# Expert results scattered to the rows of their nodes, and read back as plain tiles

## The chip, the cores and the metric

The program runs on one core of one Trainium2 chip. The metric is the device time of one execution in microseconds (us); lower is better. The engines are PE (matrix multiply), DVE (vector), ACT (activation), POOL (GpSimd, which also issues the indirect DMAs) and SP (which issues the plain DMAs). They run side by side and wait for each other by semaphores; a DMA runs on 16 shared DMA engines and raises a semaphore when it has landed.

## The reference

A graph network of four layers on 3125 nodes of 256 numbers. Each layer has a graph part over 50000 edges and then a mixture of experts, in which every node goes to its best one or two experts:

```
x = x + gnn_l(layernorm(x), src, dst, edge_weight)          # l = 0..3
x = x + ffn_l(layernorm(x))                                 # a mixture of experts
# L0: 16 experts, the best 2, weighted by a softmax of the 2, relu, hidden 512, then a layernorm
# L1:  8 experts, the best 2, unweighted, gelu, hidden 512
# L2:  8 experts, the best 2, weighted by the softmax, gelu, hidden 512
# L3: 32 experts, the best 1, unweighted, relu inside and behind, hidden 64
# one expert:  y = act(x @ w1[e] + b1[e]) @ w2[e] + b2[e]
```

The change touches only the four mixtures of experts.

## The kernel before

The 3125 nodes are padded to 3200, which is 25 tiles of 128 rows (NT = 25, NPAD = 3200). `K.x`, `K.xn` and `K.agg` keep them on the chip. `K.table` is a copy in HBM of the normed rows, 1 KB each.

`moe` runs one mixture of experts in three stages, each with a barrier of all engines behind it.

**`route`** finds for each node its one or two experts. `place` gives every pair of a node and a pick a slot: the slots are sorted by expert, and each expert's slots are padded to whole chunks of 128. There are 65, 57, 57 and 56 chunks in the layers L0 to L3. `items_of_slots` turns this round with matmuls: `r.idx` says for each slot which node it holds. A slot that holds none gets node 0. `r.slots` says for each node and pick which slot it has.

**`routed_ffn`** runs over the chunks. One turn handles several chunks at different steps, and the order on each engine is fixed by the program:

- SP loads the weights of chunk i (w1, then w2, 512 KB each in L0 to L2 and 64 KB each in L3) into a ring of four when chunk i-4 is summed, and stores the finished chunk i-4 to `K.slot_rows` as a plain block of 128 KB (L1527).
- POOL copies one column of indices (L1538) and gathers the 128 rows of chunk i from `K.table` by an indirect DMA (L1540) into a ring of four. It waits only until PE has transposed chunk i-4.
- PE transposes chunk i (L1553, waits for the gather), multiplies chunk i-1 by w1 (L1564, waits for its weights), and multiplies chunk i-2 by w2 and adds b2 (L1579, L1581). It does this in that order, so nothing overtakes the transposes of chunk i.
- ACT applies the activation. DVE copies the transposed rows out of PSUM (L1625) and then the result of chunk i-2 into a ring of four, `yr` (L1633, or L1631 with the relu of L3). The semaphore behind that copy is `written`.

**`combine`** reads the results back. For each of the 25 tiles POOL gathers 128 rows of `K.slot_rows` per pick (L1656, a ring of four tiles), and DVE adds them to the node rows, weighted (L1672) or not (L1670). That is 50 gathers in L0, L1 and L2 and 25 in L3.

Of the kernel before, what the change touches and what calls it, by code (L numbers as in the profile page):

```python
# [16 lines left out]
FP = mybir.dt.float32  # L17
BF = mybir.dt.bfloat16
I32 = mybir.dt.int32
# [31 lines left out]
BIG = float(2.0 ** 99)  # L51
BLOCKS = P // HEADS
# [89 lines left out]
class Routing:  # L142
# [3 lines left out]
    def __init__(self, st, picks, experts, weighted):  # L146
        self.chunks = token_chunks(picks, experts)
        self.bin = st.sb("bin", [1, self.chunks], I32)
        self.idx = st.sb("idx", [P, self.chunks], I32)
        self.slots = [st.sb(f"slots{p}", [P, NT], I32) for p in range(picks)]  # L150
        self.weights = [st.sb(f"weight{p}", [P, NT]) for p in range(picks)] if weighted else None


class Core:


    def __init__(self, nc, st):
        self.iota = st.sb("iota", [P, PIECES])
        self.ident = st.sb("ident", [P, P])
        self.ident_bf = st.sb("ident_bf", [P, P], BF)  # L160
        self.ones = st.sb("ones", [P, P])
        self.before = st.sb("before", [P, P])
# [5 lines left out]
        self.slot_rows = nc.dram_tensor("slot_rows", (token_chunks(2, 16) * P, D), FP, kind="Internal").ap()  # L168
# [133 lines left out]
def place(nc, K, total, picks, parts, bins, cols, slots, chunk_bin):  # L302
# [5 lines left out]
    with stage(nc) as st:  # L308
# [11 lines left out]
        with nc.Block() as block:  # L320

            @block.tensor
            def _(pe):
                pe.wait_ge(rows, 1)
                count_products(nc, K, st_bufs, parts, bins).then_inc(counted, 1)
                count_bins(nc, K, pe, past, compared)

            @block.vector
            def _(dve):
                link = linker(dve, chain)  # L330
                V = nc.vector
# [3 lines left out]
                for mask, row, slot in picks:  # L335
# [7 lines left out]
                    if slot is not None:  # L343
                        link(V.tensor_copy(slot, posi[:, :]))
                    V.tensor_scalar(lane[:, :], posi[:, :], P - 1, None, ALU.bitwise_and)
                    link(V.tensor_scalar(chunk[:, :], posi[:, :], 7, None, ALU.logical_shift_right))
                    if slot is None:
                        link(V.scalar_tensor_tensor(row, lane[:, :], float(slots), chunk[:, :], ALU.mult, ALU.add))
                    else:
                        V.tensor_copy(row[0], lane[:, :])  # L350
                        link(V.tensor_copy(row[1], chunk[:, :]))
                chunk_bins(nc, K, dve, link, ce, ends, past, compared, chunk_bin)
# [27 lines left out]
def items_of_slots(nc, K, lane, chunk, item, out):  # L380


    n, chunks = lane.shape[1], out.shape[1]
    cols = item.shape[1]
    group = 5
    with stage(nc) as st:
        lanes = st.sb("lanes", [P, n, P])
        at = st.sb("at", [P, n, chunks])
        made, summed, done = st.sem("made"), st.sem("summed"), st.sem("done")
        with nc.Block() as block:  # L390

            @block.vector
            def _(dve):
                for a in range(0, n, group):
# [3 lines left out]
                    for c in range(a, a + group):  # L398
                        last = nc.vector.tensor_scalar(at[:, c, :], K.iota[:, 0:chunks], chunk[:, c:c + 1],
                                                       item[:, c % cols:c % cols + 1], ALU.is_equal, ALU.mult)  # L400
# [1082 lines left out]
def routed_ffn(nc, K, r, w1, b1, w2, b2, func, relu_out):  # L1483
# [6 lines left out]
    R = 4  # L1490
    with stage(nc) as st:
# [8 lines left out]
        idxr = st.sb("idxr", [P, R], I32)  # L1500
# [8 lines left out]
        biased, staged, passed, turned, copied, hidden, acted, summed, written = (  # L1509
            st.sem(x) for x in ("biased", "staged", "passed", "turned", "copied", "hidden", "acted", "summed", "written"))  # L1510
# [128 lines left out]
def combine(nc, K, slots, weights, first, dst):  # L1639

    picks = len(slots)
    R = 4
    with stage(nc) as st:
        rows = st.sb("rows", [P, R * picks, D])
        gathered = [st.sem(f"gathered{j}") for j in range(R)]
        added = st.sem("added")
        with nc.Block() as block:  # L1647

            @block.gpsimd
            def _(pool):  # L1650
                for t in range(NT):
                    j = t % R
                    if t >= R:
                        pool.wait_ge(added, picks * (t - R + 1))
                    for p in range(picks):
                        nc.gpsimd.indirect_dma_start(rows[:, j * picks + p, :], None, K.slot_rows,  # L1656
                                                     bass.IndirectOffsetOnAxis(ap=slots[p][:, t:t + 1], axis=0))\
                            .then_inc(gathered[j], 16)

            @block.vector  # L1660
            def _(dve):
                def step(t, j, k):
                    dve.wait_ge(gathered[j], 16 * picks * (k + 1))
                    for p in range(picks):
                        row = rows[:, j * picks + p, :]
# [5 lines left out]
                        else:  # L1671
                            ins = nc.vector.scalar_tensor_tensor(tile_of(dst, t), row, weights[p][:, bass.ds(t, 1)],  # L1672
                                                                 tile_of(onto, t), ALU.mult, ALU.add)
                        ins.then_inc(added, 1)

                steps(dve, NT, R, 0, step)


def route(nc, K, r, gate, experts, picks, mode):
# [3 lines left out]
    with stage(nc) as big:  # L1683
# [4 lines left out]
        token = big.sb("token", [P, NT])  # L1688
# [3 lines left out]
        with stage(nc) as st:  # L1692
# [9 lines left out]
            with nc.Block() as block:  # L1702
# [15 lines left out]
                def _(dve):  # L1718
# [3 lines left out]
                    link(V.tensor_copy(token[:, :], found_i[:, :]))  # L1722
# [33 lines left out]
        place(nc, K, total[:, :], [(masks[p][:, :], (lane[:, part[p]], chunk[:, part[p]]), r.slots[p][:, :])  # L1756
                                   for p in range(picks)], P, experts, NT, r.chunks, r.bin[:, 0:r.chunks])
        items_of_slots(nc, K, lane[:, :], chunk[:, :], token[:, :], r.idx[:, 0:r.chunks])


def moe(nc, K, gate, w1, b1, w2, b2, picks, mode, func, relu_out=False, after=None):
    experts = w1.shape[0]
    with stage(nc) as st:
# [3 lines left out]
        if after is None:  # L1767
            combine(nc, K, r.slots, r.weights, K.x, K.x)
        else:
            combine(nc, K, r.slots, r.weights, K.xn, K.agg)  # L1770
# [724 lines left out]
```

## Time and profile before

| | us |
|---|---|
| median of 3 runs | 7273.42 (7272.43 to 7277.8) |
| the profiled execution | 7274.26 |
| its span in the trace | 7272.5 |

| busy in the span | us | share |
|---|---|---|
| PE | 5194.4 | 71% |
| DVE | 2883.7 | 40% |
| POOL | 2272.3 | 31% |
| ACT | 1151.5 | 16% |

The shares are averages over some forty stages that have different limits. What a change in the mixtures of experts is worth is read from those stages alone. A row of a timeline gives the start in us, the time in us, the engine, the line, the operation, what is written and read, how many instructions are merged in the row, and in square brackets how long the engine was idle before and what ended that. PEclk is the granted clock of PE: 1.00 is 2.4 GHz, 0.50 is 1.2 GHz.

### The profile page before, as it was taken

How to read it: one execution, taken by the hardware profiler on the slowest of the kernel's cores; microseconds unless marked ns; L12 is line 12 of the kernel's file. 1: busy time of each engine (PE TensorE's matmuls, PEld its weight loads, DVE VectorE, ACT ScalarE, POOL GpSimd, SP SyncE). 2: the span in 40 equal slices, each digit the busy share in tenths (PEclk: the TensorE clock that was granted, in tenths of full speed). 3: DMA queues.
4: the chain of work that ended last, by engine and by line, in shares of the span. 5: the costliest groups of instructions: out<-in, count | busy, mean ns of one | idle time of the engine just before them, and what ended most of it. 6: DMA issues, size and time to landing. Idle time of an engine off the chain costs nothing. (4 is left out here: it accounts for less than half of the span.)

```text
span 7272.5 us, 90469 instructions
## 1 busy us (share of the span) xinstructions
PE 5194.4 (71%) x22163; PEld 3355.2 (46%) x22212; DVE 2883.7 (40%) x6141; ACT 1151.5 (16%) x2799; POOL 2272.3 (31%) x2586
## 2 busy tenths in 40 slices
PE   5428077797956979377747676657779498989967
PEld 4314055445742568243435433345768344444443
DVE  4455177404122041456567455576341202010152
ACT  2302044101210022111100211100222101001020
POOL 2753500171235502267712077712002300000013
PEclk9999999997978979688879889889879798999955
DMA  0000022241963339289946199945019441424224
GB/s 14 2 1 2 25 90 90 113 155 44 303 203 131 109 98 320 78 261 305 306 135 201 57 301 303 290 133 169 14 47 317 147 146 50 170 68 152 86 54 123
DMA packets 565625, 1019.91 MB, mean 140 GB/s; under 512 B 118046, under 2 KB 376201, under 8 KB 563529
## 3 DMA queue, kind: packets, MB, share of 16 engines
q1 hardware_dynamic: 435288, 744.39, 30.3%
q0 software_dynamic: 111328, 273.18, 12.4%
q10 hardware_dynamic: 18832, 0.17, 0.2%
q8 instruction: 89, 1.46, 0.1%
q14 instruction: 88, 0.71, 0.0%
HBM read 802.59 MB, written 214.82 MB: 140 GB/s over the span
## 5 line engine op out<-in xcount | busy, mean ns | idle before, releaser
L1118 PE MATMUL banks<-ring,xn 128*128 128x512 f32 (+1 forms) x3500 | 1359.6, 551 | 174.6 <-DMA ring<-adjacency 174.6
L1118 PEld LDWEIGHTS banks<-ring,xn 128*128 128x128 f32 x3500 | 629.4, 192 | 892.7 <-issue 716.3
L961 POOL DMA_INDIRECT rows<-pairs,idxr x832 | 814.7, 979 | 239.1 <-issue 216.8
L1850 PE MATMUL banks<-agg,hotT 128*128 x1664 | 644.2, 496 | 211.5 <-issue 203.3
L373 POOL DMA_INDIRECT dst_table<-nodes_pay,nodes_row x392 | 378.7, 966 | 754.7 <-DVEq L1086 586.4
L373 POOL DMA_INDIRECT bin_table<-bins_pay,bins_row x392 | 458.2, 1169 | 428.0 <-DVE nodes_row L745 151.7
L1706 POOL IOTA found_i<- 128x25 int32 x4 | 0.6, 151 | 1767.5 <-ACTq L1702 1347.0
L1850 PEld LDWEIGHTS banks<-agg,hotT 128*128 128x128 f32 x1664 | 311.7, 228 | 493.4 <-issue 484.6
L2102 PE MATMUL banks<-msg,hot 128*128 128x264 f32 x1664 | 429.1, 402 | 131.6 <-issue 99.7
L1025 PE MATMUL banks<-spans,lanes 128*128 128x256 f32 x1440 | 359.1, 393 | 205.8 <-issue 73.7
L1823 DVE TENSOR_TENSOR prod<-banks,rows 128x512 f32<-128x512 f32 x416 | 267.9, 686 | 428.6 <-DMA rows<-pairs,idxr 302.1
L2102 PEld LDWEIGHTS banks<-msg,hot 128*128 128x128 f32 x1664 | 302.9, 192 | 257.5 <-issue 215.0
L1564 PE MATMUL banks<-xT,w1r 128*128 128x128 f32 (+1 forms) x3088 | 418.1, 289 | 0.8 <-issue 0.3
L1579 PE MATMUL banks<-w2r,hT 128*128 128x256 f32 (+1 forms) x1544 | 409.3, 405 | 8.8 <-ACT hT L1600 8.8
L1025 PEld LDWEIGHTS banks<-spans,lanes 128*128 128x128 f32 x1440 | 260.1, 190 | 305.7 <-issue 277.2
L2295 DVE TENSOR_SCALAR yT<-banks,bs 128x512 f32<-128x512 f32 (+1 forms) x42 | 27.2, 688 | 913.4 <-PE banks L2276 913.4
L1564 PEld LDWEIGHTS banks<-xT,w1r 128*128 128x128 f32 (+1 forms) x3088 | 379.3, 196 | 21.3 <-issue 20.8
L1777 DVE TENSOR_TENSOR hot<-iota,by_dst_pay 128x512 f32<-128x512 f32 x416 | 286.0, 688 | 168.0 <-PE banks L2102 160.8
L1600 ACT ACTIVATE hT<-banks,b1T 128x128 f32<-128x128 f32 (+1 forms) x772 | 224.8, 368 | 785.6 <-PE banks L1564 720.7
L2085 POOL COPY msg<-scores 128x32 f32 (+1 forms) x208 | 154.3, 743 | 557.8 <-PE banks L2102 395.8
L1336 PE MATMUL banks<-w,xT 128*128 128x256 f32 (+4 forms) x1100 | 311.2, 415 | 5.7 <-DMA w<-in_L_gnn_Wv 3.3
L1633 DVE COPY yr<-banks 128x256 f32<-128x256 f32 x179 | 76.1, 425 | 600.1 <-PE banks L1581 600.1
(353 smaller groups left out, 6962.3 us busy)
## 6 DMA issues: line engine op xcount, KB each, us to landing
ring<-adjacency SPq DMA_DIRECT2D x150, 1280.0 KB
spill<-rows SPq DMA_DIRECT2D x208, 512.0 KB
rows<-spill SPq DMA_DIRECT2D x208, 512.0 KB
w1r<-in_L_ffn_W SPq DMA_DIRECT2D x114, 512.0 KB
w2r<-in_L_ffn_W SPq DMA_DIRECT2D x114, 512.0 KB
adjacency<-strips SPq DMA_DIRECT2D x13, 3200.0 KB
w1r<-in_L_ffn_w SPq DMA_DIRECT2D x65, 512.0 KB
w2r<-in_L_ffn_w SPq DMA_DIRECT2D x65, 512.0 KB
```

The source lines that it names most:

```text
L373: self.nc.gpsimd.indirect_dma_start(self.table, bass.IndirectOffsetOnAxis(ap=self.row[:, c:c + 1], axis=0), self.pay[:, c * W:(c + 1) * W] ...
L961: nc.gpsimd.indirect_dma_start(rows[:, row, :], None, table, bass.IndirectOffsetOnAxis(ap=idxr[:, at + g:at + g + 1], axis=0))\
L1025: nc.tensor.matmul(K.banks[:, bass.ds((v % 16) * SPAN_S, SPAN_S)], lanes[:, j, q, :], spans[:, j, q, :], start=False, stop=True, skip_grou ...
L1118: last = nc.tensor.matmul(K.ps[2 * (g % 2) + o][:, 0:wd], x[:, t * D + o * P:t * D + (o + 1) * P], ring[:, n % R, 0:wd // cols, q * SPAN_S ...
L1336: last = nc.tensor.matmul(bank, xT[:, 1 - j, s * P:(s + 1) * P], w[:, s, at:at + o[0]], start=(s == 0), stop=(s == nsrc * KD - 1))
L1564: last = nc.tensor.matmul(K.ps[2 + jj % 2][0:hm, h * P:(h + 1) * P], w1r[:, jj, s, h * hm:(h + 1) * hm], xT[:, jj % 2, s * P:(s + 1) * P], ...
L1579: nc.tensor.matmul(bank, hT[:, jj % 2, h * P:(h + 1) * P], w2r[:, jj, h, :], start=(h == 0), stop=False)
L1600: last = nc.scalar.activation(hT[:, j % 2, h * P:(h + 1) * P], K.ps[2 + j % 2][0:hm, h * P:(h + 1) * P], func, bias=b1T[:, bass.ds(e * nh ...
L1777: return nc.vector.tensor_tensor(hot, K.iota[:, 0:P].unsqueeze(1).broadcast_to([P, GS, P]), at.unsqueeze(2).broadcast_to([P, GS, P]), ALU. ...
L1823: last = nc.vector.tensor_tensor(prod[:, jj % 2, hh * 2 * D:(hh + 1) * 2 * D].rearrange("p (c d) -> p c d", d=D), K.ps[2 + 2 * (jj % 2) + ...
L1850: last = nc.tensor.matmul(K.ps[2 + 2 * (jj % 2) + g // 2][:, g % 2 * D:(g % 2 + 1) * D], hotT[:, jj % 2, g * P:(g + 1) * P], tile_of(q, t) ...
L2102: nc.tensor.matmul(K.banks[:, bass.ds((v % BANKS) * 512, W)], hot[:, j % 2, g, :], msg[:, j % 2, g, :], start=False, stop=True, skip_group ...
```

## The change

Results are put in HBM in the order of the nodes. `K.home_rows` has one row at 0, then 3200 rows for the first picks, 3200 rows for the second picks, and behind them (from `SPARE`) one spare row for each slot. `r.home` says for each slot its row: 1 + node for a first pick, 1 + 3200 + node for a second one, and a spare row of its own for a slot that holds no node. `items_of_slots` finds both `r.home` and `r.idx` (six DVE operations on 128 x 56 to 65 numbers behind the matmuls, where one stood). `r.slots` and its copy in `place` go.

In `routed_ffn` SP no longer stores. POOL scatters each finished chunk by an indirect DMA from `yr`, three turns behind the gathers: in turn i it gathers chunk i and then waits until chunk i-3 is written and scatters it. Its loop is written out, and it takes its indices from `r.idx` and `r.home` directly, without the copy. At the end POOL waits for the scatters, which SP did for the stores.

In `combine` SP loads five tiles per DMA (640 KB, rows of 1 KB) into two buffers per pick; POOL does nothing. DVE's operations are the same, and its loop is written out.

```
@@ items_of_slots
                 dve.wait_ge(summed, 1)
-                nc.vector.tensor_copy(out, K.ps[0][:, 0:chunks]).then_inc(done, 1)
+                dve.wait_ge(numbered, 1)
+                link(V.tensor_copy(own[:, :], own_i[:, :]))
+                link(V.scalar_tensor_tensor(spare[:, :], K.ps[0][:, 0:chunks], 0.0, own[:, :], ALU.is_equal, ALU.mult))
+                V.tensor_tensor(home, K.ps[0][:, 0:chunks], spare[:, :], ALU.add)
+                link(V.tensor_scalar(second[:, :], K.ps[0][:, 0:chunks], float(NPAD), -float(NPAD), ALU.is_gt, ALU.mult))
+                link(V.scalar_tensor_tensor(row[:, :], K.ps[0][:, 0:chunks], -1.0, second[:, :], ALU.add, ALU.add))
+                V.tensor_scalar(idx, row[:, :], 0.0, None, ALU.max).then_inc(done, 1)
...
@@ routed_ffn
+    LAG = 3
...
             @block.sync
-                    if runs(i - R, n):
-                        sp.wait_ge(written, i - R + 1)
-                        sp.dma_start(tile_rows(K.slot_rows, i - R), yr[:, j, :]).then_inc(stored[j], 16)
-
-                steps(sp, n, R, R, step)
-                for j in range(R):
-                    sp.wait_ge(stored[j], 16 * ((n + R - 1 - j) // R))
+
+                steps(sp, n, R, 0, step)
...
             @block.gpsimd
-                def step(i, j, k):
-                    if runs(i, n):
-                        wait_count(pool, turned, i - R + 1)
-                        nc.gpsimd.tensor_copy(idxr[:, j:j + 1], r.idx[:, bass.ds(i, 1)]).then_inc(staged, 1)
-                        wait_staged(pool, staged, i + 1, passed)
-                        nc.gpsimd.indirect_dma_start(rows[:, j, :], None, K.table,
-                                                     bass.IndirectOffsetOnAxis(ap=idxr[:, j:j + 1], axis=0))\
-                            .then_inc(gathered[j], 16)
-                steps(pool, n, R, 0, step)
+                for i in range(n + LAG):
+                    if i < n:
+                        if i >= R:
+                            pool.wait_ge(turned, i - R + 1)
+                        nc.gpsimd.indirect_dma_start(rows[:, i % R, :], None, K.table,
+                                                     bass.IndirectOffsetOnAxis(ap=r.idx[:, i:i + 1], axis=0))\
+                            .then_inc(gathered[i % R], 16)
+                    if i >= LAG:
+                        c = i - LAG
+                        pool.wait_ge(written, c + 1)
+                        nc.gpsimd.indirect_dma_start(K.home_rows, bass.IndirectOffsetOnAxis(ap=r.home[:, c:c + 1], axis=0),
+                                                     yr[:, c % R, :], None).then_inc(stored[c % R], 16)
+                for j in range(R):
+                    pool.wait_ge(stored[j], 16 * ((n + R - 1 - j) // R))
...
@@ combine
-                        nc.gpsimd.indirect_dma_start(rows[:, j * picks + p, :], None, K.slot_rows,
-                                                     bass.IndirectOffsetOnAxis(ap=slots[p][:, t:t + 1], axis=0))\
-                            .then_inc(gathered[j], 16)
+            @block.sync
+            def _(sp):
+                for g in range(NT // G):
+                    if g >= 2:
+                        sp.wait_ge(added, picks * G * (g - 1))
                     for p in range(picks):
+                        at = 1 + p * NPAD + g * G * P
+                        sp.dma_start(rows[:, g % 2 * picks + p, :, :],
+                                     K.home_rows[at:at + G * P, :].rearrange("(t p) d -> p t d", p=P))\
+                            .then_inc(loaded[g % 2], 16)
```

## Rows read from the trace of the kernel before

**Rows 1.** Busy time by stretch: L0's and L3's expert turns, then the four combines.

```profile
core 0: us, PE busy (x) PEld busy (x) DVE busy (x) ACT busy (x) POOL busy (x), PEclk, DMA share, GB/s
1845.00:2097.00 252.00, 251.33 (x1651) 213.30 (x1651) 48.18 (x123) 69.84 (x244) 66.11 (x114) 1.00 0.97 314
...
7051.00:7217.00 166.00, 166.00 (x478) 84.79 (x477) 44.99 (x106) 19.24 (x53) 57.48 (x99) 0.50 0.46 123
2106.60:2173.90 67.30, 0.00 (x0) 0.00 (x0) 24.21 (x50) 0.00 (x0) 49.45 (x50) 0.51 0.33 98
2926.90:2992.40 65.50, 0.00 (x0) 0.00 (x0) 21.25 (x50) 0.00 (x0) 47.79 (x50) 0.50 0.35 100
5685.60:5752.10 66.50, 0.00 (x0) 0.00 (x0) 24.21 (x50) 0.00 (x0) 48.62 (x50) 0.50 0.34 99
7225.10:7258.40 33.30, 0.00 (x0) 0.00 (x0) 10.64 (x25) 0.00 (x0) 23.69 (x25) 0.50 0.34 98
```

**Rows 2.** Who waited for whom in L0's expert turns: PE's only wait for a DMA.

```profile
PE banks L1564 <- DMA w2r<-in_L_ffn_w: 0.2, 1, 0.2
```

**Rows 3.** Timeline of one turn of L0's experts.

```profile
1952.31 0.44 PE L1553 MATMUL banks<-ident,rows 128*128 128x128 f32 x2
1952.41 0.42 DVE L1633 COPY yr<-banks 128x256 f32<-128x256 f32 x1 [3.30 <-PE banks L1581]
...
1952.56 0.38 SPq L1523 DMA_DIRECT2D w1r<-in_L_ffn_w  x1
...
1953.04 0.41 SPq L1524 DMA_DIRECT2D w2r<-in_L_ffn_w  x1
...
1953.90 0.98 POOL L1540 DMA_INDIRECT rows<-table,idxr  x1 [0.81 <-POOL idxr L1538]
...
1956.40 0.44 PE L1553 MATMUL banks<-ident,rows 128*128 128x128 f32 x2
```

**Rows 4.** Timeline of L0's combine: gathers of POOL and additions of DVE.

```profile
2107.89 0.94 POOL L1656 DMA_INDIRECT rows<-slot_rows,slots  x1 [0.30 <-issue]
...
2110.63 0.48 DVE L1672 SCALAR_TENSOR_TENSOR agg<-rows,weight,xn 128x256 f32<-128x256 f32 x1 [7.29 <-DMA rows<-slot_rows,slots]
2111.15 0.48 DVE L1672 SCALAR_TENSOR_TENSOR agg<-rows,weight,agg 128x256 f32<-128x256 f32 x1
...
2120.91 0.48 DVE L1672 SCALAR_TENSOR_TENSOR agg<-rows,weight,xn 128x256 f32 x1 [1.66 <-DMA rows<-slot_rows,slots]
...
2121.67 1.15 POOL L1656 DMA_INDIRECT rows<-slot_rows,slots  x1 [0.30 <-DVE agg L1672]
```

**Rows 5.** Groups of instructions on POOL: a scatter of 128 rows.

```profile
L373 POOL DMA_INDIRECT dst_table<-nodes_pay,nodes_row x392 | 378.7, 966 | 754.7 <-DVEq L1086 586.4 <-issue 118.3 <-POOLq L129 49.7
```

**Rows 6.** Timeline at the start of L2's experts: a small load, and the second gather.

```profile
5435.97 0.37 SPq L1517 DMA_DIRECT2D b2s<-in_L_ffn_b  x1
...
5437.54 0.28 DVE L1614 CAST b2p<-b2s 8x256 bf16<-8x256 f32 x1 [1.32 <-DMA b2s<-in_L_ffn_b]
...
5439.14 1.06 POOL L1540 DMA_INDIRECT rows<-table,idxr  x1 [0.82 <-POOL idxr L1538]
...
5445.24 0.29 PEld L1553 LDWEIGHTS banks<-ident,rows 128*128 128x128 f32 x2 [2.41 <-DMA rows<-table,idxr]
```

**Rows 7.** DMA traffic in L0's expert turns, 1850 to 2080.

```profile
DMA packets 55087, 72.90 MB, mean 317 GB/s; under 512 B 3565, under 2 KB 39046, under 8 KB 55084
```

**Rows 8.** Timeline of one turn of L3's experts.

```profile
7145.18 0.69 PE L1553 MATMUL banks<-ident,rows 128*128 128x128 f32 x2
7145.40 0.42 DVE L1631 TENSOR_SCALAR yr<-banks 128x256 f32<-128x256 f32 x1 [2.11 <-PE banks L1581]
...
7148.31 0.69 PE L1553 MATMUL banks<-ident,rows 128*128 128x128 f32 x2
```

**Rows 9.** Timeline at the end of L1's routing: one small DVE operation.

```profile
2676.67 0.22 DVE L403 CAST idx<-banks 128x57 int32<-128x57 f32 x1 [5.20 <-PE banks L410]
```

**Rows 10.** Busy time by stretch: a graph stage in which PE waits often.

```profile
950.00:1350.00 400.00, 288.27 (x1161) 208.30 (x1160) 287.63 (x725) 159.12 (x298) 0.00 (x0) 1.00 0.21 90
```

More of the change, by code:

```diff
@@ L51 @@
 BIG = float(2.0 ** 99)
+SPARE = 1 + 2 * NPAD
 BLOCKS = P // HEADS
@@ L149, in __init__ @@
         self.idx = st.sb("idx", [P, self.chunks], I32)
-        self.slots = [st.sb(f"slots{p}", [P, NT], I32) for p in range(picks)]
+        self.home = st.sb("home", [P, self.chunks], I32)
         self.weights = [st.sb(f"weight{p}", [P, NT]) for p in range(picks)] if weighted else None
@@ L334, in _ @@
                 link(V.tensor_scalar(base[:, :], base[:, :], -1.0, None, ALU.add))
-                for mask, row, slot in picks:
+                for mask, lanes, chunks in picks:
                     m3 = mask.rearrange("p (b c) -> p b c", c=cols)
@@ L342, in _ @@
                     link(V.tensor_copy(posi[:, :], pos[:, :]))
-                    if slot is not None:
-                        link(V.tensor_copy(slot, posi[:, :]))
                     V.tensor_scalar(lane[:, :], posi[:, :], P - 1, None, ALU.bitwise_and)
                     link(V.tensor_scalar(chunk[:, :], posi[:, :], 7, None, ALU.logical_shift_right))
[L347 to L351, printed above, removed]
+                    V.tensor_copy(lanes, lane[:, :])
+                    link(V.tensor_copy(chunks, chunk[:, :]))
                 chunk_bins(nc, K, dve, link, ce, ends, past, compared, chunk_bin)
@@ L377, in whole, with items_of_slots @@
                 pool.wait_ge(self.landed[h], 16 * sent[h])
-def items_of_slots(nc, K, lane, chunk, item, out):
-    n, chunks = lane.shape[1], out.shape[1]
-    cols = item.shape[1]
+def items_of_slots(nc, K, lane, chunk, item, home, idx):
+    n, chunks = lane.shape[1], home.shape[1]
     group = 5
@@ L388, in items_of_slots, with _ @@
         at = st.sb("at", [P, n, chunks])
+        row, second, own, spare = (st.sb(x, [P, chunks]) for x in ("row", "second", "own", "spare"))
+        own_i = st.sb("own_i", [P, chunks], I32)
+        chain, numbered = st.sem("chain"), st.sem("numbered")
         made, summed, done = st.sem("made"), st.sem("summed"), st.sem("done")
         with nc.Block() as block:
+            @block.gpsimd
+            def _(pool):
+                nc.gpsimd.iota(own_i[:, :], pattern=[[P, chunks]], base=SPARE, channel_multiplier=1).then_inc(numbered, 1)
             @block.vector
@@ L1508, in routed_ffn @@
         b2_loaded, split, chain, spread = (st.sem(x) for x in ("b2_loaded", "split", "chain", "spread"))
-        biased, staged, passed, turned, copied, hidden, acted, summed, written = (
-            st.sem(x) for x in ("biased", "staged", "passed", "turned", "copied", "hidden", "acted", "summed", "written"))
+        biased, turned, copied, hidden, acted, summed, written = (
+            st.sem(x) for x in ("biased", "turned", "copied", "hidden", "acted", "summed", "written"))
         w1v = w1.rearrange("e (k p) h -> p e k h", p=P)
@@ L1636, in _, with combine @@
                 steps(dve, n, 2 * R, 2, step)
-def combine(nc, K, slots, weights, first, dst):
-    picks = len(slots)
-    R = 4
+def combine(nc, K, picks, weights, first, dst):
+    G = 5
     with stage(nc) as st:
-        rows = st.sb("rows", [P, R * picks, D])
-        gathered = [st.sem(f"gathered{j}") for j in range(R)]
+        rows = st.sb("rows", [P, 2 * picks, G, D])
+        loaded = [st.sem(f"loaded{j}") for j in range(2)]
         added = st.sem("added")
         with nc.Block() as block:
[L1649 to L1654, printed above, removed]
+            @block.sync
[3 more added lines that the diff above has]
+                        sp.wait_ge(added, picks * G * (g - 1))
                     for p in range(picks):
-                        nc.gpsimd.indirect_dma_start(rows[:, j * picks + p, :], None, K.slot_rows,
-                                                     bass.IndirectOffsetOnAxis(ap=slots[p][:, t:t + 1], axis=0))\
-                            .then_inc(gathered[j], 16)
+                        at = 1 + p * NPAD + g * G * P
+                        sp.dma_start(rows[:, g % 2 * picks + p, :, :],
+                                     K.home_rows[at:at + G * P, :].rearrange("(t p) d -> p t d", p=P))\
+                            .then_inc(loaded[g % 2], 16)
             @block.vector
             def _(dve):
-                def step(t, j, k):
-                    dve.wait_ge(gathered[j], 16 * picks * (k + 1))
+                for t in range(NT):
+                    g = t // G
+                    if t % G == 0:
+                        dve.wait_ge(loaded[g % 2], 16 * picks * (g // 2 + 1))
                     for p in range(picks):
-                        row = rows[:, j * picks + p, :]
+                        row = rows[:, g % 2 * picks + p, t % G, :]
                         onto = first if p == 0 else dst
@@ L1721, in _ @@
                     dve.wait_ge(numbered, 1)
-                    link(V.tensor_copy(token[:, :], found_i[:, :]))
+                    for p in range(picks):
+                        V.tensor_scalar(token[:, p * NT:(p + 1) * NT], found_i[:, :], float(1 + p * NPAD), None, ALU.add)
                     if mode == "top_of_softmax":
@@ L1755, in route @@
         part = [slice(p * NT, (p + 1) * NT) for p in range(picks)]
-        place(nc, K, total[:, :], [(masks[p][:, :], (lane[:, part[p]], chunk[:, part[p]]), r.slots[p][:, :])
+        place(nc, K, total[:, :], [(masks[p][:, :], lane[:, part[p]], chunk[:, part[p]])
                                    for p in range(picks)], P, experts, NT, r.chunks, r.bin[:, 0:r.chunks])
-        items_of_slots(nc, K, lane[:, :], chunk[:, :], token[:, :], r.idx[:, 0:r.chunks])
+        items_of_slots(nc, K, lane[:, :], chunk[:, :], token[:, :], r.home[:, :], r.idx[:, :])
 def moe(nc, K, gate, w1, b1, w2, b2, picks, mode, func, relu_out=False, after=None):
@@ L1767, in moe @@
         if after is None:
-            combine(nc, K, r.slots, r.weights, K.x, K.x)
+            combine(nc, K, picks, r.weights, K.x, K.x)
         else:
-            combine(nc, K, r.slots, r.weights, K.xn, K.agg)
+            combine(nc, K, picks, r.weights, K.xn, K.agg)
             layer_norm(nc, K, K.agg, K.agg, affine=after, residual=True)
```

12 lines of the change are left out of this document (6 added, 6 removed).

## The prediction

> **What bounds the kernel now.** I read busy time by stretch first, because the whole span hides the four mixtures of experts. In the expert turns of L0 PE is busy for 251.3 of 252.0 us at the granted clock 1.00, and in L3 for 166.0 of 166.0 us at 0.50 [rows 1]; the stretches of L1 and L2 read like L0's. The waits agree: PE waited 0.2 us for a DMA in 252 us [rows 2]. So PE sets the pace there. One turn takes 1956.40 - 1952.31 = 4.1 us in L0 to L2 [rows 3] and 7148.31 - 7145.18 = 3.13 us in L3 [rows 8]. POOL and SP have slack: the gather of a chunk is issued four turns ahead and SP's store holds up nobody. The DMA engines have little slack in L0 to L2 (share 0.97) and much in L3 (0.46) [rows 1].
>
> In the combines it is the other way round: PE does nothing, DVE works 24.2 of 67.3 us, POOL 49.5 [rows 1]. One gather costs POOL 0.94 us and a gap of 0.30 us before the next [rows 4], and 50 x 1.25 = 62.5 us plus the start make up the 67.3. POOL's issuing is the bound; DVE waits for gathers. The four combines last 67.3 + 65.5 + 66.5 + 33.3 = 232.6 us [rows 1], with nothing beside them.
>
> **The change part by part.**
>
> *Combine, removed and added.* The 175 gathers go; ten plain loads of 640 KB (five in L3) come. Their rate is bounded by [rows 7]: 317 GB/s in a mix of 1 KB and 2 KB rows. Two loads, one per pick, are 1.31 MB: 4.2 us. From issue to use a small plain load takes 0.4 + 1.2 us (issued at 5435.97 in 0.37 us, used by DVE at 5437.54 [rows 6]). So the first five tiles are there at 5.8 us. DVE needs 10 x 0.52 = 5.2 us for them (2110.63 to 2111.15 per operation [rows 4]), 10 x 0.46 in L1 and 5 x 0.46 in L3 (21.25 / 50 = 0.42 busy [rows 1] and the same gap). There are two buffers, so group g is loaded when DVE has done group g-2. L0: groups 0 and 1 end at 11.0 and 16.2; group 2 lands at 16.8 and ends at 22.0, group 3 ends at 27.2, group 4 lands at 27.8 and ends at 33.0. By the same steps L1 takes 30.8, L2 33.0, L3 18.0: together 115, a gain of **118 us**. At 200 GB/s (6.6 us for a pair) it would be 92; with the loads all hidden behind DVE's first five tiles 120.
>
> *Experts, what goes.* The index copy and the loop's bookkeeping on POOL (0.81 us of waiting per chunk [rows 3]) and SP's store: all of it lies beside PE's work, so it gains nothing in steady state.
>
> *Experts, the new wait.* This is the heart of it. POOL's program becomes: gather j-1, wait until chunk j-4 is written, scatter it, gather j. Behind the new wait stands the next gather, and PE's transposes of chunk j wait for that, and everything else of PE behind them, since PE works in order. Chunk j-4 is written at the end of PE's turn j-2. The gather that was issued four turns ahead now has only turn j-1 to land in. What must fit into it, from the end of turn j-2 (1952.31 [rows 3]):
>
> - DVE's copy to `yr` ends at 1952.83: 0.52 us [rows 3].
> - POOL wakes: from DVE's end at 2121.39 to 2121.67, 0.28 us, and the woken instruction took 1.15 instead of 0.95 us [rows 4].
> - The scatter: 0.97 us [rows 5], to 1.15 when woken; gap 0.30; the gather 0.95 us [rows 4]. So the gather is out at 3.0 to 3.2 us; I take 3.1.
> - It lands. Idle engines: 2108.83 to 2110.63, 1.80 us [rows 4]. With weights queued: 5440.20 to 5445.24, 5.04 us [rows 6].
>
> For the landing in L0 to L2 I choose between the two by what is queued. SP issues w1 and w2 of the next chunk 0.25 and 0.73 us into the turn [rows 3], ahead of the scatter and the gather; 1.05 MB at 317 GB/s take 3.3 us, from about 0.25 + 0.38 + 1.2 = 1.8 to 5.1 us. In [rows 6] two chunks' weights, 2.1 MB, were issued before that gather; at 317 GB/s they take 6.6 us, and the gather landed about when these would have. So it is served behind weights issued before it: 5.1, and 0.4 us each for gather and scatter (131 KB): 5.5 to 5.9, taken as **5.8 us** after the end of turn j-2.
>
> A turn takes T, and turn j cannot begin before the end of turn j-2 plus this latency. Two turns then take T + latency, so the mean turn is (4.1 + 5.8) / 2 = 4.95 us: 0.85 more. The first four chunks of a layer are gathered without the wait, which leaves 61 + 53 + 53 = 167 chunks: **+142 us**. Bounds: idle landing, 3.0 + 1.8 = 4.8, gives 4.45 and +59; half of the next chunk's weights getting ahead as well (another 1.65 us: about 7.1) gives 5.6 and +250. Not below +59: even the idle sum exceeds 4.1.
>
> L3: yr is done at 0.64 us [rows 8], then the same steps, 3.2 us; its weights are small and the DMA engines half idle [rows 1], so landing 1.80: 5.0 us. (3.13 + 5.0) / 2 = 4.07, 0.94 more, 52 chunks: **+49 us** (4.8: +43; 6.0: +75).
>
> *Small terms.* Routing: five more linked DVE operations of 0.22 us [rows 9] with some 0.08 us between, less one copy per pick: +1 per layer. End of a stage: a scatter is 1.1 us later than SP's store. Start: the first gather is a copy earlier, -1. Sum +1 per layer, **+4** (0 to 8).
>
> *PE's clock.* PE's gaps could cost it the 2.4 GHz level. In the graph stage from 950 to 1350 us PE is busy 288 of 400 us and the clock stays 1.00 [rows 10]; the new turns keep it busy 4.1 / 4.95 = 83%. Cost nothing; otherwise see the rivals.
>
> **Sum**: -118 + 142 + 49 + 4 = +77 us. The profiled execution took 7274.26 us for a span of 7272.5, 0.8 above the median of 7273.42; the difference is applied to the median: **7350 us**.
>
> **The rivals.**
>
> 1. *The gather is served promptly.* If the DMA engines alternate between POOL's queue and SP's, it lands some 2.1 us after its issue: latency 5.2, turn 4.65, +92 in L0 to L2, in all -118 + 92 + 49 + 4 = +27: **7300** (7255 to 7325). For it: 1.80 in the combine; longer turns take the DMA engines off saturation (1.31 MB in 4.95 us). Against it: the 5.04 us. The Trainium skill states such a rule (DMA: Bandwidth & Descriptors, section Queues, rings and completion order): each DMA engine goes round the queues it has work for, packet by packet, so POOL's gather would wait for one packet only; the 5.04 us of this trace speak against it.
> 2. *The wait is hidden, faster.* If the written chunk came early enough for the latency to stay within a turn, the combine's gain would stand alone: -118 + 4, **7160**. It decides at a latency of 4.1 us (3.13 in L3); the fixed steps alone are 3.0 and an idle landing 1.8, which speaks against it. Break-even for the whole kernel lies at (118 - 49 - 4) / 167 x 2 + 4.1 = 4.9 us, near the idle sum: rival 1's lower end is a small gain.
> 3. *The next weights get ahead, too*: latency 7.1, **+185, 7458** with the rest as forecast.
> 4. *PE falls to 1.2 GHz.* The same matmuls at half the clock: turns of about 8 us, (8.0 - 4.95) x 167 = 510 on top, **7860**. It would have to stay there although PE then has no gaps. [rows 10] speak against it.
>
> **How the numbers follow.** Forecast 0.55 (its own range 7310 to 7410), rival 1 0.28, rival 2 0.05, rival 3 0.09, rival 4 0.03. The low bounds together (-120 + 59 + 43) give 7255, the high ones (-92 + 250 + 75 + 8) 7514; all four dear ends at once are left out: 7255 to 7490. About 0.2%, 14.5 us, is what a measurement of this kernel can tell from no change. Faster: rival 2 and a fifth of rival 1, 0.11. Within: nearly half of rival 1, 0.13. Slower: 0.76.
>
> **What would show it.** In the changed profile PE's transposes should wait for the gather in every second turn of all four layers, and the groups should show a DMA as PE's releaser; the turn's mean should be 4.95 us and 4.07. POOL should wait on DVE's copy to yr ahead of each scatter. The combines should last about 33 us and 18 with DVE over 70% busy. It is wrong if PE stays without waits (rival 2), if the turns are near 4.5 (rival 1), or if the loads in the combine come at far below 300 GB/s.

## The result and the profile after

The changed kernel takes 7497.41 us (median, 7487.34 to 7515.33), the kernel before 7273.15 in the same comparison: a ratio of 1.031 (95% interval 1.030 to 1.032), **224 us slower**. The forecast was 7350 with a range of 7255 to 7490: the sign was right, the size was not. The profiled execution took 7490.35 us for a span of 7488.4, 216 us above that of before.

The busy time by stretch of the changed kernel, the expert turns of L0, L1, L2 and L3 (busy us and count of each engine, granted clock, DMA share, GB/s):

```profile
1850.00:2180.00 330.00, 254.62 (x1570) 213.19 (x1569) 48.94 (x116) 66.79 (x235) 114.11 (x116) 0.96 0.71 230
2770.00:3050.00 280.00, 214.99 (x1311) 181.28 (x1310) 39.89 (x96) 55.22 (x194) 96.13 (x98) 0.95 0.71 228
5580.00:5850.00 270.00, 208.17 (x1302) 174.69 (x1303) 40.66 (x97) 54.92 (x192) 95.06 (x97) 0.97 0.72 234
7210.00:7430.00 220.00, 160.89 (x456) 80.72 (x454) 42.55 (x101) 18.50 (x51) 99.70 (x102) 0.50 0.33 91
```

PE was busy all the time in these stretches [rows 1]; now it is busy 77% of the time in L0, L1 and L2 and 73% in L3. The DMA share fell from 0.97 to 0.71 with it, so it is no longer the DMA engines' mean rate that is short; what PE waits for comes next. Two further things show: the clock of L0 to L2 is no longer 1.00 but 0.95 to 0.97, and POOL is busier by the scatters and still two thirds idle.

Who waited for whom in L0's turns (1850 to 2180; us in total, times, longest), the answer to [rows 2]:

```profile
PE banks L1562 <- DMA rows<-table,idx: 75.1, 47, 2.7
```

PE's transposes of a chunk wait for its gather, 47 times for 58 chunks, where PE waited 0.2 us before. The groups of instructions count it for the whole kernel (busy us, mean ns of one, then the idle time before and what ended it). First the kernel before, then the changed one:

```profile
L1564 PE MATMUL banks<-xT,w1r 128*128 128x128 f32 (+1 forms) x3088 | 418.1, 289 | 0.8 <-issue 0.3 <-DMA w2r<-in_L_ffn_w 0.2
L1579 PE MATMUL banks<-w2r,hT 128*128 128x256 f32 (+1 forms) x1544 | 409.3, 405 | 8.8 <-ACT hT L1600 8.8
...
L1553 PE MATMUL banks<-ident,rows 128*128 128x128 f32 x470 | 118.9, 341 | 36.4 <-DMA rows<-table,idxr 36.4
```

```profile
L1550 POOL DMA_INDIRECT home_rows<-yr,home x235 | 233.9, 995 | 761.3 <-DVE yr L1642 635.9
L1573 PE MATMUL banks<-xT,w1r 128*128 128x128 f32 (+1 forms) x3088 | 439.9, 299 | 1.3 <-DMA w2r<-in_L_ffn_w 1.3
...
L1588 PE MATMUL banks<-w2r,hT 128*128 128x256 f32 (+1 forms) x1544 | 423.3, 416 | 8.1 <-ACT hT L1609 7.2
...
L1562 PE MATMUL banks<-ident,rows 128*128 128x128 f32 x470 | 118.9, 341 | 317.6 <-DMA rows<-table,idx 317.1
```

The transposes waited 317.6 us where they waited 36.4 us in the kernel before: **+281**. The multiplications by w1 and w2 took 439.9 and 423.3 us where they took 418.1 and 409.3: **+36**, the same instructions at a lower clock. POOL's scatters wait for DVE's copy to `yr`, as the change has it. From the start of its first transposes to that of its last the expert turns of the four layers take 367.8, 317.9, 308.9 and 233.8 us, before 272.3, 229.0, 229.1 and 170.6: +327 us together. The mean turn, without the first eight of a layer, is 5.67, 5.70 and 5.51 us in L0 to L2 (4.1 before) and 4.36 in L3 (3.13 before).

One stalled turn in the timeline of L0, against [rows 3]:

```profile
1959.40 0.28 PE L1590 MATMUL banks<-b2r,ones 3*128 x1
1959.71 0.42 DVE L1642 COPY yr<-banks 128x256 f32<-128x256 f32 x1 [3.30 <-PE banks L1590]
...
1959.82 0.43 PE L1562 MATMUL banks<-ident,rows 128*128 128x128 f32 x2
1959.84 0.37 SPq L1533 DMA_DIRECT2D w1r<-in_L_ffn_w  x1
1960.31 0.42 SPq L1534 DMA_DIRECT2D w2r<-in_L_ffn_w  x1
...
1960.42 0.99 POOL L1550 DMA_INDIRECT home_rows<-yr,home  x1 [4.49 <-DVE yr L1642]
1961.71 0.97 POOL L1544 DMA_INDIRECT rows<-table,idx  x1 [0.30 <-issue]
1963.75 0.28 PE L1590 MATMUL banks<-b2r,ones 3*128 x1
1964.19 0.37 SPq L1533 DMA_DIRECT2D w1r<-in_L_ffn_w  x1
...
1966.77 0.44 PE L1562 MATMUL banks<-ident,rows 128*128 128x128 f32 x2 [2.74 <-DMA rows<-table,idx]
```

The turn ends at 1959.68. `yr` is there at 1960.13, the scatter starts at 1960.42 and holds POOL for 0.99 us, the gather follows after 0.30 us and is out at 1962.68, 3.0 us after the end of the turn: the steps of the prediction, one by one. Then it takes until 1966.77, another 4.1 us, before PE has the rows. PE's next turn ends at 1964.03, and PE stands still for 2.74 us.

The four combines, against the last four lines of [rows 1]:

```profile
2203.30:2236.50 33.20, 0.00 (x0) 0.00 (x0) 22.38 (x50) 0.00 (x0) 0.00 (x0) 0.50 0.61 197
3079.80:3110.10 30.30, 0.00 (x0) 0.00 (x0) 19.37 (x50) 0.00 (x0) 0.00 (x0) 0.50 0.64 216
5876.80:5909.50 32.70, 0.00 (x0) 0.00 (x0) 22.30 (x50) 0.00 (x0) 0.00 (x0) 0.50 0.60 201
7456.30:7474.80 18.50, 0.00 (x0) 0.00 (x0) 8.82 (x25) 0.00 (x0) 0.00 (x0) 0.50 0.58 177
```

They last 114.7 us together instead of 232.6: a gain of 118 us. So the change brings what it was priced at in the combine, and it loses 327 us ahead of it. What lies outside the expert turns and the combines grew by 7 us in the profiled execution (216 - 327 + 118).

### The profile page after: what moved, and what is told of

Same layout as the page of the kernel before. It is cut to its first block and busy times, and to the rows that moved or that the text cites. A ratio compares the mean times of both kernels' runs of the same rounds, so it can differ in the third digit from the quotient of the medians.

```text
span 7488.4 us, 88481 instructions
## 1 busy us (share of the span) xinstructions
PE 5239.5 (70%) x22163; PEld 3387.6 (45%) x22212; DVE 2887.3 (39%) x6157; ACT 1151.5 (15%) x2799; POOL 2289.6 (31%) x2415
## 5 line engine op out<-in xcount | busy, mean ns | idle before, releaser
L1550 POOL DMA_INDIRECT home_rows<-yr,home x235 | 233.9, 995 | 761.3 <-DVE yr L1642 635.9
L1573 PE MATMUL banks<-xT,w1r 128*128 128x128 f32 (+1 forms) x3088 | 439.9, 299 | 1.3 <-DMA w2r<-in_L_ffn_w 1.3
L1588 PE MATMUL banks<-w2r,hT 128*128 128x256 f32 (+1 forms) x1544 | 423.3, 416 | 8.1 <-ACT hT L1609 7.2
L1573 PEld LDWEIGHTS banks<-xT,w1r 128*128 128x128 f32 (+1 forms) x3088 | 395.9, 203 | 23.1 <-issue 18.4
L1562 PE MATMUL banks<-ident,rows 128*128 128x128 f32 x470 | 118.9, 341 | 317.6 <-DMA rows<-table,idx 317.1
L1588 PEld LDWEIGHTS banks<-w2r,hT 128*128 128x128 f32 (+1 forms) x1544 | 299.5, 208 | 59.3 <-issue 25.7
```

The costliest lines, as they stand in the source:

```text
L1550: nc.gpsimd.indirect_dma_start(K.home_rows, bass.IndirectOffsetOnAxis(ap=r.home[:, c:c + 1], axis=0), yr[:, c % R, :], None).then_inc(stor ...
L1573: last = nc.tensor.matmul(K.ps[2 + jj % 2][0:hm, h * P:(h + 1) * P], w1r[:, jj, s, h * hm:(h + 1) * hm], xT[:, jj % 2, s * P:(s + 1) * P], ...
L1588: nc.tensor.matmul(bank, hT[:, jj % 2, h * P:(h + 1) * P], w2r[:, jj, h, :], start=(h == 0), stop=False)
```

## The experiments

**Theory A:** the stall comes from the place of the wait in POOL's order. Gather j stands behind the scatter of chunk j-4, so it cannot be issued before the end of turn j-2 and has one turn to land in; with a latency above T the mean turn is (T + latency) / 2. **Rival B:** the scatters' traffic is what is slow, wherever the wait stands. Within A, two accounts of the late landing: **A1**, the gather is served behind the weights issued ahead of it, and **A2**, it is late for another reason (POOL's own queue with the scatter ahead, or sharing whatever the order).

### The scatter six chunks behind

```diff
-    LAG = 3
+    LAG = 6
```

> One number is changed: the scatter of chunk c stands behind gather c+6 instead of c+3, so that gather j waits for chunk j-7, written five turns earlier, and no longer for chunk j-4. All bytes, all DMAs and all waits stay. Theory A (the position of the wait in POOL's order makes the stall): PE waits for no gather, the turns are 4.1 us and 3.13 again, and the combine's gain is left alone: before's 7273 - 118, and some 2 us per layer for the later end of the experts: 7155 to 7170 us, faster than both kernels. Rival B (the scatters' traffic on the DMA engines, not the order, is what is slow): the turns stay at 4.4 us or more, 7210 to 7500 us.

Measured: 7163.32 us (7162.14 to 7172.0), ratio to before 0.986 (0.984 to 0.987). The stretches of L0, L1 and L3:

```profile
1850.00:2090.00 240.00, 237.44 (x1561) 201.59 (x1561) 44.85 (x115) 66.43 (x232) 111.82 (x114) 1.00 0.95 315
2680.00:2880.00 200.00, 199.97 (x1318) 170.05 (x1317) 38.30 (x98) 56.03 (x196) 93.52 (x96) 1.00 0.96 319
...
6950.00:7100.00 150.00, 150.00 (x432) 76.72 (x432) 40.73 (x96) 17.25 (x48) 93.70 (x96) 0.50 0.46 125
```

PE is busy 99% of the time or more again, its clock in L0 to L2 is 1.00, with every scatter still there. The turn is 4.10 us (4.15 in L0) and 3.13. The kernel is faster than both others, as Theory A had it. One number in POOL's order decides about 334 us. Rival B falls: the scatters' traffic at a DMA share of 0.96 costs PE nothing as long as the gathers are early. What is left, 7163 - 7273 = -110, is the combine's -118 and a rest of +8; the forecast put it down to 2 us per layer for the later end of the experts, and the section on the prediction shows that these ends cost more and that time was gained elsewhere.

### The scatter four chunks behind

```diff
-    LAG = 3
+    LAG = 4
```

> The scatter of chunk c stands behind gather c+4 instead of c+3: the gather has two turns (8.2 us) of slack instead of one. The changed kernel's mean turn of 5.6 us implies a latency of 2 x 5.6 - 4.1 = 7.1 us from the end of a turn to the landing of the gather behind the scatter. Theory A: 7.1 us fit into 8.2, so nothing stalls: 7155 to 7180 us, within 10 us of the run with six. If the latency is longer in part of the turns, 9 us and more, a third of what is over is left per turn: (8.2 + 9) / 3 = 5.7 is no turn, so the mean would be at most (8.2 + 9 + 4.1 - 4.1) / 4 = 4.3: +35 us. Rival B (traffic, not order): as the changed kernel, 7400 to 7500 us.

Measured: 7168.91 us (7165.81 to 7169.8), ratio 0.986 (0.984 to 0.988). The turns are 4.17, 4.16 and 4.15 in L0 to L2, against 4.15, 4.10 and 4.10 with six. Two turns of slack, 8.2 us, cover the latency of 6.75 us but for 13 turns of L0 to L2, 7 us in all; the 5.6 us between the two runs are about the size of what single runs of one kernel differ by.

### The scatter two chunks behind

```diff
-    LAG = 3
+    LAG = 2
```

> The scatter of chunk c stands behind gather c+2: gather j waits for chunk j-3, which is written at the end of turn j-1, so it has no turn left to land in. Theory A: the mean turn is T + latency = 4.1 + 6.75 = 10.85 us in L0 to L2 and 3.13 + 5.4 = 8.5 us in L3: 7497 + 167 x (10.85 - 5.63) + 52 x (8.5 - 4.35) = 8585 us (8450 to 8700) at the full clock. If PE's clock falls to 1.2 GHz in the gaps (it is busy 38% of such a turn), the matmuls of a turn take up to 4 us longer in L0 to L2: 8590 + 167 x 4 = 9250 us. If the stall did not follow the slack: nowhere near, under 8200 us.

Measured: 8999.49 us (8998.04 to 9007.25), ratio 1.238, between the two numbers given. The timeline of L0 and a stretch of it:

```profile
2000.03 0.99 POOL L1550 DMA_INDIRECT home_rows<-yr,home  x1 [11.49 <-DVE yr L1642]
2001.33 0.97 POOL L1544 DMA_INDIRECT rows<-table,idx  x1 [0.30 <-issue]
2005.76 0.69 PE L1562 MATMUL banks<-ident,rows 128*128 128x128 f32 x2 [6.57 <-DMA rows<-table,idx]
2006.24 3.62 PE L1573 MATMUL banks<-xT,w1r 128*128 128x128 f32 x16
2009.65 2.96 PE L1588 MATMUL banks<-w2r,hT 128*128 128x256 f32 x8
2012.54 0.28 PE L1590 MATMUL banks<-b2r,ones 3*128 x1
```

```profile
1900.00:2500.00 600.00, 300.03 (x1224) 260.86 (x1223) 38.21 (x90) 52.70 (x184) 88.31 (x90) 0.65 0.31 98
8500.00:8900.00 400.00, 152.14 (x430) 76.32 (x430) 40.24 (x96) 17.41 (x48) 92.04 (x94) 0.50 0.17 47
```

Every turn stalls, by 6.65 us in the mean in L0 to L2. With no turn of slack the stall is the latency itself, the time from the end of a turn to the next transposes. In the stalled turns of the changed kernel it is 6.75 us in the mean, which agrees. The turn is 13.3 us and not 10.85, because the work in it is longer: sixteen multiplications by w1 take 3.62 us where they take 1.95 at the full clock, and the granted clock of the stretch is 0.65. In the turn shown the granted clock is 0.50 from 2001.55, within the gap, to 2011.79, and 1.00 from there to the end of the turn at 2012.82: PE works at 1.2 GHz after the gap and comes back to 2.4 GHz late in the turn. The same multiplications in a turn of the kernel before, at 1.00:

```profile
1952.58 1.95 PE L1564 MATMUL banks<-xT,w1r 128*128 128x128 f32 x16
```

L3, where PE is at 1.2 GHz anyway, has no such term: 8.56 us, with 3.13 + 5.4 = 8.5 expected.

### No reload of the weights

```diff
-                steps(sp, n, R, 0, step)
+                for i in range(R):
+                    step(i, i, 0)
...
-                        pe.wait_ge(fetched[jj], 32 * ((k if j else k - 1) + 1))
+                        pe.wait_ge(fetched[jj], 32)
```

> The changed kernel, but SP loads weights for the first four chunks of a layer only, and PE multiplies all later chunks by these: what is left out is the reloading of the experts' weights, and with it 1.05 MB per chunk of DMA traffic in L0 to L2. Theory A1 (gather behind weights): with nothing queued ahead but the scatter the gather lands some 1.8 to 2.2 us after its issue, latency 4.9 to 5.3, mean turn 4.5 to 4.7: 7497 - 167 x 1.05 = 7320 us (7300 to 7350). Rival A2 (POOL's own queue, the scatter ahead, is what is slow): latency 6.5 or more, turn 5.3 or more, 7440 to 7500 us. L3, where the weights are small, should move by under 15 us by either.

Measured: 7311.04 us (7309.55 to 7311.39), ratio 1.006 (1.004 to 1.007). DMA issues in L0's turns (count, then KB and the median us from issue to landing where the view has them), of the changed kernel first and then of this one:

```profile
w1r<-in_L_ffn_w SPq DMA_DIRECT2D x58, 512.0 KB
w2r<-in_L_ffn_w SPq DMA_DIRECT2D x58, 512.0 KB
home_rows<-yr,home POOLq DMA_INDIRECT x58
rows<-table,idx POOLq DMA_INDIRECT x58, 4.7
```

```profile
rows<-table,idx POOLq DMA_INDIRECT x58, 2.8
```

Without the weights in front the gather takes 2.8 us from issue to landing instead of 4.7. The scatter ahead of it in POOL's queue is still there, so POOL's own queue is not what made it late. The turns are 4.68, 4.61 and 4.64 us, in pairs of 4.1 and 5.0: with 2.8 - 0.97 = 1.8 us for the landing and some 0.2 to PE's start, the latency is 3.1 + 2.0 = 5.1 and (4.1 + 5.1) / 2 = 4.6. L3 stays at 4.28 us (4.36 in the changed kernel). A1 holds; A2 falls for the scatter, not yet for sharing.

For sharing, the trace's records of single DMA packets decide as far as they go. Without the reload the first 4 KB packet of POOL's queue starts 1.56 us after the scatter's start in L0 (eight of ten: 1.56 to 1.57). In the run with the scatter two chunks behind, where every turn stalls alike, it starts after 3.6 us (3.5 to 3.7). In the two us between, the 16 DMA engines are busy all the time with packets of the weights, some 530 of them, and start none of POOL's. So in these turns the scatter, and the gather behind it, come after the weights and do not share with them. That the scatter was ready for the engines after 1.56 us in that run too is inferred: the records show packets, not requests.

### POOL waits, SP stores

```diff
-                        nc.gpsimd.indirect_dma_start(K.home_rows, bass.IndirectOffsetOnAxis(ap=r.home[:, c:c + 1], axis=0),
-                                                     yr[:, c % R, :], None).then_inc(stored[c % R], 16)
...
+                    if runs(i - R, n):
+                        sp.wait_ge(written, i - R + 1)
+                        sp.dma_start(K.home_rows[bass.ds((i - R) * P + 1, P), :], yr[:, j, :]).then_inc(stored[j], 16)
```

> The changed kernel with POOL's wait for the written chunk kept, but without the scatter behind it: SP stores the chunk as a plain block (what is left out is the placing of the rows by node, so that the combine adds rows of other nodes). It prices the scatter's own 1.27 us on POOL (0.97 and a gap of 0.30) on the way to the gather. Theory A3 (the price adds: the gather lands a fixed time after its issue): latency 6.75 - 1.3 = 5.45 us in L0 to L2, mean turn down by 0.65, L3 by 0.6: 7497 - 167 x 0.65 - 52 x 0.6 = 7357 us (7330 to 7385). Rival A1' (the landing is pinned to the end of the weights, so an earlier issue only waits longer): latency 6.3, turn down by 0.2 in L0 to L2: 7497 - 33 - 31 = 7433 us (7410 to 7460).

Measured: 7464.63 us (7458.7 to 7470.65), ratio 1.027 (1.025 to 1.028), above the ranges of both theories. DMA issues in L0's turns:

```profile
w1r<-in_L_ffn_w SPq DMA_DIRECT2D x57, 512.0 KB, 4.5
w2r<-in_L_ffn_w SPq DMA_DIRECT2D x57, 512.0 KB, 5.4
home_rows<-yr SPq DMA_DIRECT2D x57, 128.0 KB
rows<-table,idx POOLq DMA_INDIRECT x57, 6.0
```

The gather is issued 1.3 us earlier and takes 6.0 us instead of 4.7: it lands when it did. The latency is 6.85 us (6.75 with the scatter), and the turns are 5.80, 5.72 and 5.77. In L0 to L2 the scatter's 1.27 us on POOL cost nothing at all; the landing is pinned to the end of the weights, whose second half takes 5.4 us from its issue. The run takes away POOL's time, but perhaps not the bytes in front of the gather: SP's store, 128 KB like the scatter, is issued behind the weights while POOL still sends the gather (in one turn of L0 at 2003.06, the gather from 2002.51 to 2003.46). In L3, with 64 KB of weights, the price adds as A3 has it: 3.75 us instead of 4.36, so 1.2 us of latency, and its turns take 202.6 us instead of 233.8, 31 us less. L0 to L2 take 20 us more together in the profiled execution; the rest of its gain, 13 us, lies outside the turns. A3 is right in L3 alone, A1' in L0 to L2, where even its 33 us did not come.

### The weights behind POOL's program

```diff
                         wait_count(sp, summed, i - R + 1)
+                        wait_count(sp, issued, i - R + 1)
...
                             .then_inc(gathered[i % R], 16)
+                        if i >= R:
+                            pool.sem_inc(issued, 1)
```

> The changed kernel, with one more wait on SP: the weights of chunk j (j of 4 or more) are issued only when POOL has issued gather j, some 3.1 us after the end of turn j-2 instead of 0.25 us after it. All bytes stay, and the weights keep over 4 us until PE wants them. Theory A1 (the gather lands late because it is served behind the weights that SP issued ahead of it): the latency falls from 7.1 to 5.0 to 5.4 us, the mean turn in L0 to L2 from 5.6 to 4.6 to 4.75, and the time to 7497 - 167 x 0.95 = 7340 us (7315 to 7370). Rival A2 (the landing is late for another reason: the scatter ahead of it in POOL's own queue, or the sharing of the DMA engines whatever the order): the turns stay at 5.5 us or more, 7470 to 7510 us.

Measured: 7597.39 us (7593.61 to 7606.42), ratio 1.045: neither. The edit did not do what it was made for:

```profile
2003.29 0.28 PE L1594 MATMUL banks<-b2r,ones 3*128 x1
...
2004.31 0.37 SPq L1535 DMA_DIRECT2D w1r<-in_L_ffn_w  x1
2004.31 0.99 POOL L1554 DMA_INDIRECT home_rows<-yr,home  x1 [6.54 <-DVE yr L1646]
2004.77 0.42 SPq L1536 DMA_DIRECT2D w2r<-in_L_ffn_w  x1
...
2005.60 0.97 POOL L1546 DMA_INDIRECT rows<-table,idx  x1 [0.30 <-issue]
```

SP issues the weights at the moment at which the scatter starts, 1.3 us before the gather does. The weights are only 0.6 us later than in the changed kernel (0.74 us after the end of the turn instead of 0.16) and still ahead of the gather. So it does not test A1 against A2. It says one thing all the same: weights that are later, and still in front, make it worse. The gather takes 5.0 us instead of 4.7. PE waits 93.0 us in L0's turns instead of 75.1, and its clock is 0.91 there. Of the 0.67 us that a turn of L0 grew, 0.31 are waits (17.9 / 58) and the rest slower matmuls.

### The weights when ACT has done chunk j-2

```diff
-                        wait_count(sp, summed, i - R + 1)
+                        if not isinstance(i, int) or i >= R:
+                            sp.wait_ge(acted, i - 1)
```

> The changed kernel, but SP issues the weights of chunk j when ACT has done chunk j-2 (some 3 us into turn j-1), and no longer at the end of turn j-2. The run that let SP wait for POOL's program moved the weights by 0.5 us only, still ahead of scatter and gather; here they are issued when the gather has left POOL. All bytes stay; they still have over 5 us until PE wants them. Theory A1 (the landing is late because scatter and gather are served behind weights issued ahead of them): landing 2.0 us as in the run without the reload, latency 5.1, mean turn 4.6 to 4.7: 7497 - 167 x 0.95 = 7340 us (7310 to 7370). Rival A2 (the weights' bytes slow the gather whatever the order, by sharing): landing 3.0 us or more, turn 5.2 or more, 7430 to 7500 us.

Measured: 7409.21 us (7406.71 to 7416.1), ratio 1.019 (1.018 to 1.021), 88 us under the changed kernel and between the two theories. PE's wait in L0's turns:

```profile
PE banks L1563 <- DMA rows<-table,idx: 54.2, 55, 2.5
```

The landing takes 3.05 us in the mean instead of 3.7, the latency is 6.1, the turn 5.16 to 5.25. A1's 2.0 us for the landing came out wrong, and 3.05 is what A2 had forecast for sharing. The records say why all the same, and it is the order again. A chunk's weights are under way for 5.6 us (median in L0) of a turn of 5.2 us, so there is hardly a moment for a gather to be issued into with none in flight: the weights of the chunk before were issued 1.2 us ahead of the scatter. The scatter's first packet starts 2.9 us after the scatter's start, where it is 1.56 without weights, and the last part of the gather lands 0.64 us (median) after the last part of those weights, as in the changed kernel. Moving the weights helps, but it does not clear the way; more slack does.

## Why the prediction was wrong in size

**The combine, -118: right.** Measured 232.6 - 114.7 = 118. In L0 the first addition comes 6.4 us after the first load's issue, with 5.8 forecast, and DVE is busy 67% of the stretch and not over 70%.

**The new wait and its place: right.** POOL's wait for `written` holds up the next gather, and PE's transposes with it. With slack of zero, one, two and four turns the mean turn of L0 is 13.3, 5.67, 4.17 and 4.15 us.

**The fixed steps of the latency, 3.1 us: right.** 3.0 in the timeline above.

**The landing in L0 to L2, 2.7 us: this is the step that failed.** The stalled turns show 3.7 in the mean, so a latency of 6.75 us and not 5.8. The order that the prediction gave as the reason held: the gather is served behind the weights issued before it (without them the landing is 2.0 us, and an earlier issue brings nothing). What was wrong is when these weights are in: 5.1 us after the end of the turn, from 1.05 MB at the 317 GB/s of [rows 7]. The trace records the landing of a chunk's two loads in 32 parts, 16 each. In L0's turns of the changed kernel the middle one of the last 16 lands 4.9 us after the first load's issue (median), 5.0 us into the turn, which is the forecast; the last one lands 5.9 us after it, 6.1 us into the turn. So the mean rate told when the typical part is in, and the gather is behind the slowest. Its own last part comes 0.64 us later, with 0.8 forecast for scatter and gather. The term is short by 1.0 us, half of it per turn: 0.5 x 167 = 84 us. The 5.04 us of [rows 6] spoke for more than 2.7; the prediction put them down to a second chunk's weights and trusted the rate. It said that both chunks' weights were issued before that gather; those of the second were issued at 5439.18 and 5439.66, while the gather was being sent (5439.14 to 5440.20).

**The clock, nothing: the second term that failed.** [rows 10] show a stage with PE busy 72% at 1.00; in these turns PE is busy 77% and the clock is 0.95 to 0.97, some turns running in part at 1.2 GHz. It cost 36 us. Rival 4 had the mechanism, but as all or nothing; a part of it belonged in the range.

**L3, +49: 63 measured.** The gather takes 3.2 us from issue to landing, the stalled turns have a latency of 5.5 us instead of 5.0, and the mean turn is 4.36 instead of 4.07. **Small terms, +4:** 7 measured, but as the difference of larger ones. The last copy to `yr` of L0 ends at 2197.69 and the combine's first load is issued at 2203.28, 5.6 us later, where the first gather of before came 3.3 us after it (2103.33 to 2106.64). The ends of L0, L1, L2 and L3 come 2.3, 2.6, 2.9 and 9.5 us later in this way, 17 us together and not 1.1 each; some 10 us were gained elsewhere outside the turns. L3's end is as long in every run in which POOL scatters (12.9 us) and 5.6 us where SP stores; no run shows what fills it.

Together 84 + 36 + 14 + 3 = 137 of the 147 us between 7350 and 7497; the profiled execution, from which they are read, was itself 7 us under the median. Rival 3's price, 7.1 us, was near the truth, but not for its reason: the next chunk's weights are issued at 1964.19 in the stalled turn above, before the gather has landed, yet the gather's last part follows 0.64 us behind the last part of its own turn's weights, and this is the length of POOL's own four packets (below), so the next weights did not get ahead. Rival 1 (served promptly) is refuted in L0 to L2: its latency of 5.2 us came only where the weights were taken away. The rule of the Trainium skill that was weighed for it (DMA: Bandwidth & Descriptors, section Queues, rings and completion order: turns between queues, packet by packet) would have let the gather's few packets in between; the two us in which the engines start some 530 packets of weights and none of POOL's, and the 0.64 us behind the last weights, nearly the same in eight of ten chunks (0.63 to 0.66), speak against it here. The range missed by 7 us. Its upper end left out that all four dear ends come at once (combine, landing, L3 and small terms, 7514), and the clock, 36 us, stood in none of them, though the gap that the landing makes is what costs the clock.

**What stays open:** why the last of a chunk's parts comes 1.0 us behind the middle one. A gap before the loads is not needed for it: with the scatter six chunks behind, where the DMA engines hardly pause (share 0.95), the same two parts land 5.3 and 6.6 us after the first load's issue. The parts of a gather, all issued at once, come in over 1.3 us (median) in the changed kernel and over 0.36 without the weights, so the spread is that of the weights ahead. Which of the 16 engines is late, and why, the records do not say. Open too is why the engines start no packet of POOL's queue while the weights last.

## What to carry to other kernels

When an operation with a wait is put into an engine's in-order program, count how many turns the operations queued behind it keep, and place it so that they keep at least latency over turn time: here that is 6.75 / 4.1 = 1.6 turns, one turn of slack cost 334 us, and two and four cost next to nothing. Price a landing by the slowest row with the same things queued in front, and not by bytes over the mean rate of a saturated stretch: the rate gives the middle part, and the wait is for the last. And where a stall makes gaps on PE, put part of the clock's price into the sum.

## What the runs showed of the hardware that was not expected

- A gather of 128 KB behind 1 MB of weights landed when the weights had landed, at both times of issue that were run: 4.7 us after an issue 2.0 us into the turn, 6.0 after one 1.3 us earlier. Its last part lands 0.64 us after the last part of the weights (0.72 where SP stores). The trace's records of packets give 0.159 us for each 4 KB packet of POOL's queue; a scatter and a gather have 32 such packets each, two and two for each of 16 engines, and four take 0.64 us. That the slowest engine takes these four after all weights is inferred from this sum. The run with the weights behind POOL's program fits it: there the weights are issued as the scatter starts, and the gather's last part lands 0.32 us (median) after the last weights, the length of two packets.
- An increment of a semaphore that stands behind an indirect DMA in POOL's program released SP (issue at 2004.31) while the scatter ahead of that gather was only starting (2004.31, the gather at 2005.60), and so in chunk after chunk: here it did not tell that the gather was sent.
- With gaps of 6.65 us before each turn PE did most of its work at 1.2 GHz (3.62 us for what takes 1.95); with gaps of 1.3 us a turn in the mean (0 to 3.4) the experts' multiplications took 4% longer over the whole kernel (439.9 + 423.3 us against 418.1 + 409.3; clock 0.95 to 0.97), and with gaps of 0.5 us they took no longer (clock 1.00).
